# The shared expert's sum in the attention stage: from VectorE to TensorE and ScalarE

### What is the reference?

```python
def ffn(x):                        # per token
    top_v, top_i = top_k(x @ gate_w, 2)       # 8 experts
    combine = scatter(softmax(top_v), top_i)
    d = (silu(x @ Wg[e]) * (x @ Wu[e])) @ Wd[e]
    expert_out = einsum('te,teh->th', combine, d)
    shared = silu(x @ Sg) * (x @ Su) @ Sd
    return expert_out + shared

def attn(x):                       # linear attention, 16 heads of 8
    q, k, v = split(x @ W_attn + b_attn)
    q, k = elu(q) + 1, elu(k) + 1
    # scan over positions: kv += k v^T, ksum += k, y = (q kv) / (q ksum + 1e-6)
    return y @ W_proj + b_proj

x = x + 0.5 * ffn(layernorm(x))
x = x + attn(layernorm(x))
x = x + 0.5 * ffn(layernorm(x))
```

### What was edited?

In the attention stage, TensorE first multiplies X of the group by an fp32 identity into POS[1], and the down products add onto it. ScalarE copies the sum from POS[1] to X, behind its yaT copy, and raises the semaphore that the projection waits for. VectorE's add is gone from this stage. The factor 0.5 moves into `shared`, and the first layer's add then has the factor 1.

```diff
--- before.py
+++ after.py
@@ -767,8 +767,12 @@
                     evacuate(n, u)
                 if ready:
                     features(m + 2, 1)
+                if settle:
+                    act.wait_ge(s_shared_out, n)
                 if attend:
                     y_evacuate(m + 1)
+                if settle:
+                    act.activation(X[:, cols(m - 1, GT)], POS[1], ACT.Copy).then_inc(s_shared_added, 1)
 
             ffn[0] = 0
             act.wait_ge(s_small_weights, 16 * 11)
@@ -878,11 +882,13 @@
                     wait(pe, s_shared_added, n)
                 else:
                     pe.wait_ge(s_attention_added, m + 1)
+                    pe.matmul(POS[1], ident32[:, :], X[:, cols(n - NG, GT)], start=True, stop=False)
                 for j in range(NJ):
                     t = slice(j * P, (j + 1) * P)
                     for c in range(SC):
                         mm = pe.matmul(POS[ffn[0]][:, j * D:(j + 1) * D], hidden[u][:, c, t], SDW[:, c * D:(c + 1) * D],
-                                       start=(c == 0), stop=(c == SC - 1))
+                                       start=(m is None and c == 0),
+                                       stop=(c == SC - 1 and (m is None or j == NJ - 1)))
                 mm.then_inc(s_shared_out, 1)
 
             def attention_transposes(m):
@@ -1203,13 +1209,13 @@
                 dve.wait_ge(s_shared_ups, n * UNITS + (c + 1))
                 if c == 0:
                     wait(dve, s_shared_out, n - 1)
-                dve.scalar_tensor_tensor(out=hidden[u][:, c, :], in0=PS[ffn[0]][c][1][0:SW, :], scalar=2.0 ** -(SX + SWT),
+                dve.scalar_tensor_tensor(out=hidden[u][:, c, :], in0=PS[ffn[0]][c][1][0:SW, :], scalar=0.5 * 2.0 ** -(SX + SWT),
                                          in1=ssil[:, c, :], op0=ALU.mult, op1=ALU.mult).then_inc(s_shared_hidden, 1)
 
             def shared_add(n, g):
                 dve.wait_ge(s_shared_out, n + 1)
                 xg = X[:, cols(g, GT)]
-                dve.scalar_tensor_tensor(out=xg, in0=POS[ffn[0]], scalar=0.5, in1=xg,
+                dve.scalar_tensor_tensor(out=xg, in0=POS[ffn[0]], scalar=1.0, in1=xg,
                                          op0=ALU.mult, op1=ALU.add).then_inc(s_shared_added, 1)
 
             def ends():
@@ -1469,8 +1475,6 @@
                     features(m + 2, 1)
                 if attending:
                     divide(m + 1)
-                if settle:
-                    shared_add(n - 1, m - 1)
                 if route:
                     choose(n, u, m)
                 if ready:
```

### What did one profiled run look like?

One profiled execution on the slowest core, in us unless ns is written; L12 is line 12 of the kernel. 1 busy time (PEld: TensorE's weight loads), 2 busy tenths in 40 slices (PEclk: granted clock), 3 DMA queues, 4 the chain that ended last, 5 costly groups with the idle time before them and its releaser, 6 DMA issues. The chain is left out here.

```text
span 1218.7 us, 30637 instructions
## 1 busy us (share of the span) xinstructions
PE 993.5 (82%) x8404; PEld 758.2 (62%) x8405; DVE 852.5 (70%) x2318; ACT 623.3 (51%) x1415; POOL 823.7 (68%) x854
## 2 busy tenths in 40 slices
PE   2668675999999946888988998998864999999940
PEld 1446454889998943455555555555543898898940
DVE  6567673666666645788888888888754666666648
ACT  4455531555555533455666555665321555555545
POOL 4577773777777753557787877777743777777750
PEclk8798886999999977999999999999977999999975
DMA  9411122222222210001111111100003222222229
GB/s 278 113 52 50 51 86 58 79 75 75 79 74 80 75 58 32 32 25 42 39 35 35 52 39 41 41 17 17 27 27 89 79 76 77 77 75 79 71 100 335
DMA packets 68604, 86.58 MB, mean 71 GB/s; under 512 B 13004, under 2 KB 56209, under 8 KB 68558
## 3 DMA queue, kind: packets, MB, share of 16 engines
q1 hardware_dynamic: 51278, 52.15, 14.7%
q0 software_dynamic: 17280, 33.87, 8.4%
HBM read 44.74 MB, written 43.04 MB: 72 GB/s over the span
## 5 line engine op out<-in xcount | busy, mean ns | idle before, releaser
L490 POOL DMA_INDIRECT expert_results<-ey,eidx x284 | 294.3, 1036 | 69.6 <-issue 65.1
L479 POOL DMA_INDIRECT routed_rows<-row,idx x256 | 255.2, 997 | 73.5 <-issue 68.8
L668 ACT ACTIVATE esil<-PSUM 128x768 f32<-128x768 f32 x142 | 115.2, 812 | 249.3 <-PE PSUM L803 238.3
L1115 DVE SCALAR_TENSOR_TENSOR ehT<-eh,ehT 128x768 f16<-128x768 f32 x142 | 136.1, 959 | 149.4 <-ACT ehT L673 149.4
L801 PE MATMUL PSUM<-eT,WGU 128*128 128x256 f16 x852 | 234.3, 275 | 1.5 <-issue 0.2
L802 PE MATMUL PSUM<-eT,WGU 128*128 128x256 f16 x852 | 234.1, 275 | 0.0
L803 PE MATMUL PSUM<-eT,WGU 128*128 128x256 f16 x852 | 234.1, 275 | 0.0
L499 POOL TENSOR_TENSOR space<-qk,val 128x1152 f32<-128x1152 f32 x64 | 137.7, 2171 | 86.2 <-DVE shift L1165 56.9
L801 PE MATMUL PSUM<-WD,ehT 128*128 x852 | 162.1, 221 | 6.1 <-DVE ehT L1115 3.4
L922 PE MATMUL PSUM<-space,upto 128*128 128x320 f32 (+1 forms) x384 | 149.4, 498 | 16.9 <-POOL space L499 12.3
L802 PE MATMUL PSUM<-WD,ehT 128*128 x852 | 160.5, 221 | 0.0
(11 more groups left out here) (172 smaller groups left out, 2026.1 us busy)
## 6 DMA issues: line engine op xcount, KB each, us to landing
xe<-routed_rows SPq DMA_DIRECT2D x142, 130.0 KB, 2.1
space<-expert_results SPq DMA_DIRECT2D x32, 512.0 KB, 3.8
expert_results<-ey,eidx POOLq DMA_INDIRECT x284
X<-in_L_attn_x_dram SPq DMA_DIRECT2D x16, 256.0 KB, 5.0
routed_rows<-row,idx POOLq DMA_INDIRECT x256, 2.3
out_dram<-X SPq DMA_DIRECT2D x16, 256.0 KB, 4.3
routed_rows<-pad_rows SPq DMA_DIRECT2D x24, 130.0 KB
space<-in_L_ffn_Wg_dram SPq DMA_DIRECT2D x1, 1408.0 KB, 9.3
```

Of the source, the lines that this page charges most:

```text
L479: pool.indirect_dma_start(routed, bass.IndirectOffsetOnAxis(ap=idx[u][:, k, j:j + 1], axis=0), row[u][:, j, :], None).then_inc(s_scattered ...
L490: pool.indirect_dma_start(result, bass.IndirectOffsetOnAxis(ap=eidx[u][:, h:h + 1], axis=0), ey[u][:, h, :], None, bounds_check=K * T - 1, ...
L668: act.activation(esil[u][:, :], PSUM[:, 1536 * u:1536 * u + 768], ACT.Silu, scale=2.0 ** -(SX + SWT)).then_inc(s_block_silu, 1)
L1115: return dve.scalar_tensor_tensor(out=dst, in0=src, scalar=float(2 ** scale), in1=high, op0=ALU.mult, op1=ALU.subtract)
```

### How long did it take before?

| | before |
|---|---|
| median of 3 runs | 1219.76 us |
| profiled execution | 1220.47 us, span 1218.7 us |
| busy in the span | PE 993.5, DVE 852.5, POOL 823.7, ACT 623.3 us |
| busy from 560 to 820 us (attention stage) | PE 235.09, DVE 219.45, POOL 202.41, ACT 151.81 us of 260 |
| granted TensorE clock from 560 to 820 us | 1.00 |
| one pass of the attention loop (640.83 to 667.16, the same product) | 26.33 us |
| VectorE's add of the shared expert, attention stage | 0.684 us each |

### Did it help?

Run time went up by 1.4%.

The changed kernel took 1236.2 us (median of 6 runs, 1234.18 to 1237.55) beside 1219.28 us before (6 runs, 1217.89 to 1220.81): a ratio of 1.0138, 95% interval 1.0125 to 1.0151. The profiled execution has a span of 1234.3 us, before 1218.7. The granted clock of TensorE from 560 to 820 us is 1.00 in both.

A forecast was written before the change was run, and what follows sets the result against it. TensorE and VectorE, both nearly full, were taken to alternate as last in the attention stage. Some 14 full passes at 1.4 to 1.5 us plus about 1 us gave +21 us, 1241 us; predicted 1240 us, range 1229 to 1250.

The forecast's parts named there:

- A shorter VectorE alone gains almost nothing: Attention pass: VectorE's add and TensorE's logits end under 0.2 us apart, so removing the 0.68 us add gains almost nothing.
- The product at 0.86 us and a net loss of 0.7 to 0.9 us a pass: TensorE's identity product ahead of the down products delays the logits about 0.86 us; VectorE waits, net loss 0.7 to 0.9 us.
- The late write: ScalarE writes the sum behind its yaT copy; projection and residual write come 2.3 us later, silu at about 662.9 us.
- a slack of 0.79 us: ScalarE's silu ended at 660.64 and VectorE took it up at 661.43, so 0.79 us of the delay is absorbed.
- The sum, 1241 us with a forecast of 1240 us: Whole kernel: full and last partial attention passes add 21 us, giving 1241 us; predicted 1240 us, chance of slower 0.88.
- 1.4 to 1.5 us for each of 14 passes: Attention stage: delay left after the silu's slack, about 1.5 us a pass, counted over some 14 full passes.
- the 1 us set down for the last partial passes: End of the attention stage: the last partial passes together lose about 1 us.
- The extra product hides, the late write is absorbed, and the 0.68 us is gained: Rival: product fits TensorE's waits, write delay vanishes, VectorE gains 0.68 us in 16 adds: 1209 us; chance of faster 0.06.

### Why was the prediction right?

**The main cause.** Two things that the change brought delay VectorE in every pass, and what it took away was worth almost nothing. TensorE's identity product stands ahead of the router's logits, in a stretch in which TensorE works without a gap: with that product alone added to the kernel before, 1219.2 us became 1229.6 us. ScalarE's write stands behind its yaT copy, and the next projection waits for it: with the write in that place and no product, 1226.4 us. With neither, and VectorE's add gone, 1219.5 us. In thirteen passes of the attention stage, through which the granted clock was 1.00 in every kernel, and against the kernel with neither, the product costs 9.6 us, the late write 7.1 us, and both together 18.1 us.

**"A shorter VectorE alone gains almost nothing": shown.** The prediction argued from one pass, in which VectorE's add and TensorE's logits ended within 0.2 us of each other. The kernel without the add and with nothing on TensorE in its place took 1219.49 us beside 1219.16 us, and VectorE waited 0.46 us a pass (3.7 us in 8) for the logits instead. Its thirteen passes at full clock took 340.54 us, before 341.69 us: the add was worth 0.09 us of its 0.68 us a pass. The Trainium skill, page Perfetto Trace Analysis, section Optimizing Scalar/DVE Operations, says that moving work to ScalarE may make sense if VectorE is saturated. Here VectorE was busy for 219 of 260 us in the stage, and that share did not tell: another engine reached the same point just as late.

**The product at 0.86 us and a net loss of 0.7 to 0.9 us a pass: right.** VectorE's wait for the logits became 1.32 us, which is 0.86 us more than the 0.46 us that it waits when only the add is gone. These thirteen passes grew by 9.4 us with the product alone, 0.72 us each. Moved to where TensorE waits for GpSimd, the same product cost 0.84 us in thirteen passes (341.38 us, with neither 340.54 us). The cost was its place in TensorE's order.

**The late write: the chain was right.** The prediction had the projection's identity product start some 1.4 us behind the start of the yaT copy and 2.07 us from it to the residual write; the trace shows 1.37 and 2.07 us. It said that this reaches VectorE through the silu, less a slack of 0.79 us. A wait of 1.07 us for the silu stands there now. With the write moved ahead of the yaT copy, where ScalarE stood idle, the wait was gone and the time 1229.2 us.

**The sum, 1241 us with a forecast of 1240 us, was high: the pass was mis-sized.** It took 1.4 to 1.5 us for each of 14 passes; the 14 passes grew by 16.76 us, 1.20 us each. The first of them grew most, by 2.28 us (26.05 to 28.33 us between two residual writes), the twelve behind it by 1.22 us each, and the last, which ran in part at a lower clock, was 0.16 us shorter. The step that failed is the last one: the prediction stopped at the silu and took all that was left there for the pass. In one pass, counted from VectorE's reading of the logits to the next, it takes up the silu 0.78 us later than before (9.53 us, before 8.75 us). At the reduction to `idx` that delay is gone: VectorE waits 0.26 us less for the running sums, and a multiplication ahead of it takes 0.22 us instead of 0.80 us (below). Then it waits 0.48 us for ScalarE's copy `val`, which was there in time before, and 0.40 us of that is left at the division. The later logits add 0.80 us: 27.53 us instead of 26.33 us. First before, then after:

```profile
667.21 0.22 DVE L1199 TENSOR_REDUCE idx<-pk 128x8 uint32<-128x64 f32 x1
...
670.06 0.68 DVE L1330 SCALAR_TENSOR_TENSOR qk<-expo,PSUM 128x512 f32<-128x512 f32 x1
...
679.01 0.21 DVE L1171 TENSOR_REDUCE lg<-PSUM 128x32 f32<-128x64 f32 x1
```

```profile
672.56 0.22 DVE L1205 TENSOR_REDUCE idx<-pk 128x8 uint32<-128x64 f32 x1
...
675.97 0.69 DVE L1336 SCALAR_TENSOR_TENSOR qk<-expo,PSUM 128x512 f32<-128x512 f32 x1 [0.48 <-ACT val L637]
...
685.61 0.22 DVE L1177 TENSOR_REDUCE lg<-PSUM 128x32 f32<-128x64 f32 x1 [1.31 <-PE PSUM L835]
```

The readings of the logits ahead of them stand at 652.68 and 658.08 us. The longer wait for `val` goes with the late write: from 560 to 770.5 us it is 6.0 us after the change and 5.7 us with the late write and no product, but 2.5 us before, with the product alone, with the early write, and with neither. Also, the 1 us set down for the last partial passes was 0.24 us: from the last residual write to VectorE's last `pk` multiplication 21.82 us instead of 21.58 us.

**"The extra product hides, the late write is absorbed, and the 0.68 us is gained": did not happen.** With neither the product nor the late write, thirteen passes gained 1.15 us, where thirteen adds are 8.9 us: there was no 0.68 us a pass to gain in this place.

### What carries over to other kernels?

Before work is taken off a busy engine, look at who else arrives at its next wait: here two engines ended within 0.2 us of each other, and shortening one of them alone gained 0.09 us a pass. An added instruction costs by its place in an engine's order; the same 0.86 us product cost 9.6 us in thirteen passes ahead of the logits and 0.8 us where TensorE waited for GpSimd. When a write moves to another engine, follow what waits for it: here moving one ScalarE instruction ahead of its neighbour was worth 7 us.

### What did the runs show of the hardware?

A small VectorE multiplication of two SBUF tiles (pk, 128x64) took 742 ns on average before and 218 ns after, from 560 to 770.5 us. Before, it fell into a GpSimd add of two SBUF tiles and ended just behind it, at 667.14 us behind 667.06 us:

```profile
665.80 1.26 POOL L506 TENSOR_TENSOR X<-X,space 128x512 f32 x1
...
666.34 0.80 DVE L1196 TENSOR_TENSOR pk<-pick,posb 128x64 f32<-128x64 f32 x1
```

After, VectorE came so late that it started when the GpSimd add had ended:

```profile
643.54 1.26 POOL L506 TENSOR_TENSOR X<-X,space 128x512 f32 x1
...
644.82 0.22 DVE L1202 TENSOR_TENSOR pk<-pick,posb 128x64 f32<-128x64 f32 x1
```

So this multiplication took 0.52 us less a pass. From 560 to 770.5 us it took 0.22 to 0.29 us in the two kernels with the late write and 0.40 to 0.80 us in the five without it. The Trainium skill, page SBUF — State Buffer, section "SBUF: two separate sides", describes a port pair that VectorE and GpSimd share as an exclusive lock, held for a whole instruction; these rows agree with it. No run changed this collision by itself.
